# A router in 16-bit halves: transposes and logits of the gate moved to float16 and bfloat16, one pipeline step later

## The chip, the cores and the metric

The kernel runs on one core of a Trainium2 chip. The metric is the device time of one execution in microseconds (us). The core has TensorE (PE, with its weight loads as PEld), VectorE (DVE), ScalarE (ACT), GpSimd (POOL) and the DMA queues; SP only issues DMAs. Each engine runs its own list of instructions in order, and they wait for one another by semaphores.

## The reference

2048 rows of 512 values pass through two mixtures of experts, each with a layer norm ahead of it and a residual around it. The first takes its weights from the context and its expert from the row's token id; the second has a router of 32 experts of which each row takes eight.

```python
def _L0_xattn_ref(hidden_states, token_ids, Wg, Wu, Wd):
    expert_ids = jnp.minimum(tid // tokens_per_expert, E - 1)          # E = 4
    for e in range(E):
        g = jax.nn.silu(jnp.einsum('bsd,fd->bsf', hidden_states, Wg[e]))
        u = jnp.einsum('bsd,fd->bsf', hidden_states, Wu[e])
        y = jnp.einsum('bsf,df->bsd', g * u, Wd[e])
        out = jnp.where((expert_ids == e)[..., None], y, out)
def _moe(x, wg, w1, v1, w2):                                           # E = 32, K = 8, F = 192
    logits = x @ wg.T
    scores = jax.nn.softmax(logits, axis=-1)
    weights, idx = jax.lax.top_k(scores, K)
    weights = weights / jnp.sum(weights, axis=-1, keepdims=True)
    ...                                                                # rows sorted by expert
    h = jax.nn.silu(xs @ w1) * (xs @ v1)
    return scatter_add(h @ w2 * weights)
x = x + jnp.tanh(g_xattn[0]) * _L0_xattn_ref(_layernorm(x), itok, ctx, ctx, ctx)
x = x + jnp.tanh(g_ffn[0]) * _L0_ffn_ref(_layernorm(x), wg, w1, v1, w2)
```

## The kernel before

It has three stages. First the rows are sorted by token expert into 19 tiles of 128 rows (`XT`) and the context is transposed into `CT` as two bfloat16 parts, up to about 30 us. Then the attention stage takes the 19 tiles through a pipeline, up to about 187 us; in it the router chooses eight experts for each row. Last, DVE sorts the row-expert pairs into tiles, and the expert stage runs 148 of these from about 243 us to the end.

The change lies in the attention stage. Each engine has a `step(t)` that it runs for t = -4, -3, and so on, and in which it treats several tiles at once, each at another point of its way. The order inside `step` is the order of that engine's queue. For tile n:

- POOL gathers its rows at step n - 4 (`gather_x`, L402). DVE takes the statistics, POOL the inverse deviation (`rstd`, L394 and L396, for tile t + 2 and tile t - 2 in one go). DVE writes the normed rows `xn1` (L1012), ACT their float16 high half (L551) and POOL the low half (`low1`, L408) at step n - 2.
- PE transposes both halves at step n - 1 (`transpose_x`, L659), ACT copies them to `xT` (L536), and at step n PE makes the up product (L666, 12 matmuls). ACT takes tanh and square (L523, L530), DVE forms `gu` (L1025), ACT its bfloat16 high half (L546), DVE the low half (L1030).
- At step n + 1 PE transposes `gu` (L709), ACT copies it to `guT` (L528) and PE makes the down product (L666 again, 12 matmuls, the last thing in its step).
- At step n + 2 DVE adds the residual (`x1b`, L1002) and takes its statistics (L958, L960), POOL stores the rows (`store_x1`, L420), and DVE writes the second norm `xn2` (L1018).
- At step n + 3 ACT writes the float16 high half of `xn2` into `row` (L518) and POOL the low half (`low2`, L413). PE transposes `xn2` itself in float32 into the PSUM bank `pl` (L718), and ACT copies that to `xlT` (L541).
- At step n + 4 PE makes the 32 logits in float32 (L725), and DVE's `choose` copies them (L966) and finds the top eight (L968 to L974); ACT writes the mask `mm` (L559).
- At step n + 5 DVE's `gate` puts the weights into the row (L981 to L987), and POOL stores it to the table from which the experts' tiles are gathered (`store_row`, L428). Each of these stores waits until the one before has landed (`s_sr`).

POOL's `step` runs in the order `rstd`, `gather_x`, `store_x1`, `store_row`, `low1`, `low2`. PE's runs in the order up product, transposes of `gu`, `transpose_x`, transposes of `xn2`, logits, down product. The router's weights are transposed at step -1 into `pl` and copied by DVE to `wgT` (L997); PE waits for that copy (`s_wgc`) ahead of step 0. When the last tile's mask stands, DVE starts the sort with the counts (L1043).

Of the kernel before, what the change touches and what calls it, by code (L numbers as in the profile page):

```python
# [25 lines left out]
P = 128  # L26
# [57 lines left out]
def program(nc, x, itok, ctx4, g_x, g_f, wg, w1, v1, w2, out):  # L84
# [4 lines left out]
    with ExitStack() as ctx:  # L89
# [69 lines left out]
        xn2 = sb("xn2", [P, 2, D])  # L159
        row_w = sb("row_w", [P, X_RING, ROW // 2], U32)  # L160
        row = row_w[:, :, :].bitcast(FP16)
        xlT = sb("xlT", [P, D])
        wg_sb = sb("wg_sb", [E, D])
        wgT = sb("wgT", [P, KD, E])
        logit = sb("logit", [P, E])
        top = sb("top", [P, K])
        ntop = sb("ntop", [P, 1])
# [73 lines left out]
        py = [bank[5], bank[6]]  # L241
        pc = bank[2:6] + bank[0:2]
        pl = bank[6]
        th_ = [tg, bank[7][:, :].bitcast(BF16)]
        pg = bank[7]

# [41 lines left out]
        def x_rounds(eng, step):  # L288
            for t in range(-4, X_PEEL):
                step(At(None, t))  # L290
            with eng.Fori(0, X_LOOP) as i:
                for c in range(X_PEEL, X_PEEL + X_RING):
                    step(At(i, c, X_RING))
            for t in range(X_PEEL + X_LOOP * X_RING, XT + 5):
                step(At(None, t))

        def in_x(t):
            return t.i is not None or 0 <= t.c < XT
# [77 lines left out]
        def _(pool):  # L376
# [54 lines left out]
            def step(t, looped):  # L431
                if looped or in_x(t.plus(2)) or in_x(t.plus(-2)):
                    rstd(t, looped)
                if looped or in_x(t.plus(4)):
                    gather_x(t.plus(4))
                if in_x(t.plus(-2)):
                    store_x1(t.plus(-2))
                if in_x(t.plus(-5)):
                    store_row(t.plus(-5))
                if looped or in_x(t.plus(2)):  # L440
                    low1(t.plus(2))
                if in_x(t.plus(-3)):
                    low2(t.plus(-3))
# [1 line left out]
            pool.wait_ge(s_xready, 1)  # L445

            pool.wait_ge(s_zeroed, 64)
            for t in range(-4, XT + 5):
                step(At(None, t), X_PEEL <= t < X_PEEL + X_LOOP * X_RING)

            for t in range(XT, X_PEEL + X_LOOP * X_RING + 4):
# [47 lines left out]
        def _(act):  # L499
# [8 lines left out]
                    act.activation(CT[:, e, 0, n % KD], pc[n % len(pc)][:, :], ACT.Copy).then_inc(s_chi, 1)  # L508

            def step(t):  # L510
                u, v, a, w, b = (t.plus(k) for k in (-2, -1, -3, -4, 2))
                if t.c < 0:
                    context_high(t.c + XE)
                if in_x(a):


                    act.wait_ge(s_xn2, a.plus(1).n)
                    act.activation(row[:, a.mod(X_RING), 0:D], xn2[:, a.mod(2)], ACT.Copy).then_inc(s_hi2, 1)  # L518
                if in_x(t):

                    act.wait_ge(s_mm1, t.plus(1).n)
                    at_least(act, s_gu, t.n)
                    act.activation(th[:, :], pu[t.mod(2)][:, :], ACT.Tanh, scale=0.5).then_inc(s_th, 1)  # L523
                if in_x(v):

                    act.wait_ge(s_tg, v.plus(1).n)
                    at_least(act, s_mm2, v.n)
                    act.activation(guT[:, :], tg, ACT.Copy).then_inc(s_tge, 1)  # L528
                if in_x(t):
                    act.activation(sq[:, :], pu[t.mod(2)][:, :], ACT.Square).then_inc(s_sq, 1)  # L530
                if in_x(t.plus(1)):

                    y = t.plus(1)
                    act.wait_ge(s_tx, y.plus(1).n)
                    at_least(act, s_mm1, y.plus(-1).n)
                    act.activation(xT[:, y.mod(2)], tp[y.mod(2)], ACT.Copy).then_inc(s_txe, 1)  # L536
                if in_x(a):

                    act.wait_ge(s_tl, a.plus(1).n)
                    at_least(act, s_lg, a.n)  # L540
                    act.activation(xlT[:, :], pl[:, :], ACT.Copy).then_inc(s_tle, 1)  # L541
                if in_x(t):

                    act.wait_ge(s_gu, t.plus(1).n)
                    at_least(act, s_tg, t.plus(-1).n)
                    act.activation(guhl[:, t.mod(2), 0:D], gu[:, :], ACT.Copy).then_inc(s_ghi, 1)  # L546
                if in_x(b):

                    act.wait_ge(s_xn1, b.plus(1).n)
                    at_least(act, s_tx, b.plus(-1).n)  # L550
                    act.activation(xhl[:, b.mod(2), 0:D], xn1[:, :], ACT.Copy).then_inc(s_hi1, 1)  # L551
                if in_x(w):

                    act.wait_ge(s_nt, w.plus(1).n)
                    at_least(act, s_exm, w.n)
                    act.activation(ex[:, :], logit[:, :], ACT.Exp, bias=ntop[:, 0:1]).then_inc(s_ex, 1)

                    act.wait_ge(s_ch, w.plus(1).n)
                    act.activation(mm[:, :, dyn(w.n, 1)].rearrange("p e a -> p (e a)"), chosen[:, :], ACT.Copy,  # L559
                                   scale=x_ok[:, dyn(w.n, 1)]).then_inc(s_mm, 1)  # L560
# [61 lines left out]
        def _(pe):  # L622
# [56 lines left out]
                return lambda w, k: CT[:, dyn(e, 1), w, k].rearrange("p a d -> p (a d)")  # L679

            def step(t):
                v, a, w = t.plus(-1), t.plus(-3), t.plus(-4)
                if t.c < 0:
                    context_transposed(t.c + XE)
                    if t.c == -XE:
                        x_list_made()
                if t.c == -1:
                    router_transposed()

                    pe.wait_ge(s_chi, XE * KD - 5)  # L690
                    pe.wait_ge(s_clo, XE * KD - 5)
                if t.c == 0 and t.i is None:

                    pe.wait_ge(s_chi, XE * KD)
                    pe.wait_ge(s_clo, XE * KD)
                    pe.wait_ge(s_xexp, 1)
                    pe.wait_ge(s_wgc, 1)
                if in_x(t):

                    ctx_ = context_of(t)  # L700
                    pe.wait_ge(s_txe, t.plus(1).n)
                    at_least(pe, s_gu, t.plus(-1).n)
                    three(pu[t.mod(2)][:, :], xT[:, t.mod(2)], ctx_, True, True).then_inc(s_mm1, 1)
                if in_x(v):

                    pe.wait_ge(s_glo, v.plus(1).n)
                    at_least(pe, s_tge, v.n)
                    for c in range(2 * KD):
                        last = pe.transpose(tg[:, c * P:(c + 1) * P], guhl[:, v.mod(2), c * P:(c + 1) * P], id_b[:, :])  # L709
                    last.then_inc(s_tg, 1)  # L710
                if in_x(t.plus(1)):
                    transpose_x(t.plus(1))
                if in_x(a):

                    pe.wait_ge(s_xn2, a.plus(1).n)
                    at_least(pe, s_tle, a.n)
                    for k in range(KD):
                        last = pe.transpose(pl[:, k * P:(k + 1) * P], xn2[:, a.mod(2), k * P:(k + 1) * P], id_f[:, :])  # L718
                    last.then_inc(s_tl, 1)
                if in_x(w):  # L720

                    pe.wait_ge(s_tle, w.plus(1).n)
                    at_least(pe, s_lc, w.n)
                    for k in range(KD):
                        last = pe.matmul(pg[:, 0:E], xlT[:, k * P:(k + 1) * P], wgT[:, k], start=(k == 0), stop=(k == KD - 1))  # L725
                    last.then_inc(s_lg, 1)
                if in_x(v):

                    ctx_ = context_of(v)
                    pe.wait_ge(s_tge, v.plus(1).n)  # L730
                    at_least(pe, s_x1, v.n)
                    three(py[0][:, :], guT, ctx_, True, True).then_inc(s_mm2, 1)
# [105 lines left out]
        def _(dve):  # L838
# [123 lines left out]
            def choose(t):  # L962

                n = t.plus(1).n
                dve.wait_ge(s_lg, n)
                dve.tensor_copy(logit[:, :], pg[:, 0:E]).then_inc(s_lc, 1)  # L966
                hold(dve, s_lc, n)
                dve.max(top[:, :], logit[:, :]).then_inc(s_top, 1)  # L968
                dve.wait_ge(s_top, n)
# [19 lines left out]
                    .then_inc(s_g, 1)  # L989

            def step(t):
                u, w, b, z = (t.plus(k) for k in (-2, -4, 2, 3))
                if t.c < 0:
                    context_low(t.c + XE)
                if t.c == -1:
                    dve.wait_ge(s_wgt, 1)
                    dve.tensor_copy(wgT[:, :, :].rearrange("p k e -> p (k e)"), pl[:, 0:KD * E]).then_inc(s_wgc, 1)  # L997
                if in_x(u):

                    dve.wait_ge(s_mm2, u.plus(1).n)  # L1000
# [2 lines left out]
                        .then_inc(s_x1, 1)  # L1003
                    dve.wait_ge(s_x1, u.plus(1).n)
                    stats(u, x1b[:, u.mod(2)], st2, 1, s_st2, s_mv2)
                if in_x(t.plus(-5)):
                    gate(t.plus(-5))
                if in_x(b):

                    dve.wait_ge(s_rs, t.plus(3).n)  # L1010
# [2 lines left out]
                if in_x(u):  # L1013

                    dve.wait_ge(s_rs, t.plus(3).n)
                    at_least(dve, s_lo2, u.plus(-1).n)
                    at_least(dve, s_tl, u.plus(-1).n)
                    dve.tensor_scalar(xn2[:, u.mod(2)], x1b[:, u.mod(2)], mv[:, 1, 0:1], rs[:, 1:2], ALU.subtract, ALU.mult)\  # L1018
                        .then_inc(s_xn2, 1)
                if in_x(t):  # L1020
# [197 lines left out]
```

## Time and profile before

| What | us |
|---|---|
| median of 3 runs | 820.02 |
| lowest and highest | 816.3 and 820.08 |
| profiled execution | 815.58 |
| its span, first to last instruction | 813.8 |
| busy in the span: PE / DVE / POOL / ACT | 734.5 / 559.8 / 529.1 / 418.2 |

The span is read in its stages, as the stage that the change touches is a fifth of it. Inside that stage a start-to-start distance says more than a share of busy time: matmuls overlap, so PE counts as busy where it only waits a little. In a timeline row stand the start, the duration (of all instructions that the row merges), the engine, the line, the operation, what it writes and reads, and in square brackets the engine's idle time ahead of it with what ended that.

### The profile page before, as it was taken

What the parts mean: (1) busy time and instruction counts of PE and PEld (TensorE: products, weight loads), DVE (VectorE), ACT (ScalarE), POOL (GpSimd) and SP (SyncE); (2) the same over time, 40 slices, a digit from 0 to 9 for tenths busy, and PEclk for the clock granted to TensorE, in tenths of its full rate; (3) what the DMA queues carried; (4) which work ended last, traced back from release to release, by engine and by line L of the source; (5) the groups of instructions that cost most, each with busy time, mean ns of one, the idle gap of its engine ahead of it and who ended that gap; (6) DMA issues with size and microseconds to landing.
All of it is one profiled execution on the core that took longest, in us unless ns stands there. A gap on an engine that the chain in (4) does not pass through costs nothing.

```text
span 813.8 us, 24778 instructions
## 1 busy us (share of the span) xinstructions
PE 734.5 (90%) x5432; PEld 462.3 (57%) x5433; DVE 559.8 (69%) x1909; ACT 418.2 (51%) x983; POOL 529.1 (65%) x459
## 2 busy tenths in 40 slices
PE   4799999972579999999999999999999999999993
PEld 4446665652345665666655666666566656656662
DVE  7567888888975767666756666666677666676641
ACT  3467777752644554445545554444455455544431
POOL 2468888882024766767676676677667766667773
PEclk9999999985789999999999999999999999999998
DMA  7822332231027999999899998999999999988885
GB/s 268 242 66 78 109 120 101 97 119 42 1 93 192 214 221 206 243 220 216 199 240 241 205 214 200 211 219 251 223 211 223 230 240 209 213 207 197 156 147 91
DMA packets 85313, 145.96 MB, mean 179 GB/s; under 512 B 8960, under 2 KB 41728, under 8 KB 85280
## 3 DMA queue, kind: packets, MB, share of 16 engines
q0 software_dynamic: 38592, 98.25, 55.5%
q1 hardware_dynamic: 46688, 47.34, 18.0%
q8 instruction: 13, 0.21, 0.1%
q14 instruction: 20, 0.16, 0.1%
HBM read 94.32 MB, written 51.23 MB: 179 GB/s over the span
## 4 chain that ended last, share of the span: by engine, by line
PE 58%; issue 4%; ACT 2%; DVE 1%; DVEq 1%; ACTq 1%; DMA 1%; POOL 0%; POOLq 0%
PE bank L666 31%; PE bank L772 7%; PE bank L803 4%; PE bank L808 3%; PE bank L805 3%; PE bank L807 3%; PE bank L804 3%; PE bank L793 3%; ACT wsp L568 2%; DMA out_rows<-cstage,s_i 1%; DVEq L319 1%; DVE guT L1164 0%; DVE wsp L1141 0%; ACTq L568 0%; ACTq L319 0%
## 5 line engine op out<-in xcount | busy, mean ns | idle before, releaser
L474 POOL DMA_INDIRECT out_rows<-cstage,s_i x148 | 240.6, 1626 | 123.3 <-ACT s_i L576 49.9
L666 PE MATMUL bank<-wsp,xT 128*128 x1776 | 312.9, 326 | 6.6 <-issue 5.5
L666 PEld LDWEIGHTS bank<-wsp,xT 128*128 128x128 f16 x1776 | 167.7, 98 | 103.4 <-issue 8.3
L463 POOL DMA_INDIRECT xg<-table,g_i x152 | 151.6, 997 | 98.2 <-DVE g_i L1134 43.1
L1175 DVE SCALAR_TENSOR_TENSOR th<-sil,gw,bank 128x192 f32<-128x192 f32 x148 | 61.2, 413 | 185.2 <-ACT sil L583 178.6
L583 ACT ACTIVATE sil<-bank 128x192 f32<-128x192 f32 x148 | 48.4, 327 | 154.4 <-PE bank L666 148.4
L588 ACT ACTIVATE guhl<-th 128x192 bf16<-128x192 f32 x148 | 53.6, 362 | 110.3 <-DVE th L1175 110.3
L1148 DVE COPY xT<-bank 128x1024 f16<-128x1024 f16 x150 | 102.6, 684 | 4.2 <-PE bank L772 4.2
L575 ACT ACTIVATE cstage<-bank 128x512 f32<-128x512 f32 x148 | 87.2, 589 | 28.4 <-PE bank L808 28.4
L1141 DVE TENSOR_TENSOR wsp<-wst,wsp (+1 forms) x160 | 99.0, 684 | 0.2
L772 PE MATMUL bank<-id_h,xg 128*128 128x128 f16 x1200 | 91.5, 219 | 2.2 <-DMA xg<-table,g_i 2.2
L568 ACT ACTIVATE wsp<-wst (+1 forms) x160 | 92.5, 618 | 1.1
L772 PEld LDWEIGHTS bank<-id_h,xg 128*128 128x128 f16 x1200 | 79.5, 98 | 22.3 <-issue 2.2
L803 PE MATMUL bank<-wsp,guT 128*128 x148 | 56.2, 380 | 10.0 <-DVE guT L1164 9.8
L666 PE MATMUL bank<-CT,xT 128*128 x228 | 53.9, 387 | 4.1 <-issue 2.3
L793 PEld LDWEIGHTS bank<-id_b,guhl 128*128 128x128 bf16 x444 | 37.2, 98 | 34.7
L804 PE MATMUL bank<-wsp,guT 128*128 x148 | 56.1, 379 | 0.0
L805 PE MATMUL bank<-wsp,guT 128*128 x148 | 56.1, 379 | 0.0
L807 PE MATMUL bank<-wsp,guT 128*128 x148 | 56.1, 379 | 0.0
L808 PE MATMUL bank<-wsp,guT 128*128 x148 | 56.1, 379 | 0.0
L1164 DVE COPY guT<-bank 128x384 bf16<-128x384 bf16 x148 | 51.9, 351 | 5.6 <-PE bank L793 5.5
L666 PE MATMUL bank<-CT,guT 128*128 x228 | 52.4, 379 | 1.7 <-ACT guT L528 1.7
(220 smaller groups left out, 1025.8 us busy)
## 6 DMA issues: line engine op xcount, KB each, us to landing
wst<-in_L_ffn_w SPq DMA_DIRECT2D x32, 384.0 KB
wst<-in_L_ffn_v SPq DMA_DIRECT2D x32, 384.0 KB
wst<-in_L_ffn_w SPq DMA_DIRECT2D x32, 256.0 KB
wst<-in_L_ffn_w SPq DMA_DIRECT2D x64, 128.0 KB
cstage<-in_ctx SPq DMA_DIRECT2D x4, 1024.0 KB, 6.9
xg<-table,g_i POOLq DMA_INDIRECT x152, 5.5
out_rows<-cstage,s_i POOLq DMA_INDIRECT x148
table<-zero_row SPq DMA_DIRECT2D x4, 272.0 KB, 10.7
```

The lines of the kernel that those rows point to most:

```text
L463: pool.indirect_dma_start(hrow_w[:, r], None, table, bass.IndirectOffsetOnAxis(ap=g_i[:, r:r + 1], axis=0))\
L474: pool.indirect_dma_start(out, bass.IndirectOffsetOnAxis(ap=s_i[:, r:r + 1], axis=0), ysb[:, r], None, compute_op=ALU.add).then_inc(s_add[ ...
L568: act.activation(wsp[:, dyn(e % SLOTS, 1), 0, at], wst[:, dyn(e % 2, 1), at], ACT.Copy).then_inc(s_whi, 1)
L575: act.activation(ysb[:, t.mod(4)], py[t.mod(2)][:, :], ACT.Copy).then_inc(s_y, 1)
L666: mm_ = pe.matmul(dst, lhs[:, (part * KD + k) * P:(part * KD + k + 1) * P], weights(w, k), start=first and k == 0 and (part, w) == (0, 0), ...
L772: last = pe.transpose(tp[b][:, c * P:(c + 1) * P], hrow[:, t.mod(4), c * P:(c + 1) * P], id_h[:, :])
L803: pe.matmul(py[b][:, :], a, w2_(P, 0, 0), start=True, stop=False)
L804: pe.matmul(py[b][:, :], a, w2_(P, 1, 0), start=False, stop=False)
L805: pe.matmul(py[b][:, :], lo, w2_(P, 0, 0), start=False, stop=False)
L807: pe.matmul(py[b][:, :], c, w2_(P, 0, 1), start=False, stop=False)
L1141: dve.tensor_tensor(wsp[:, dyn(e % SLOTS, 1), 1, at], wst[:, dyn(e % 2, 1), at], wsp[:, dyn(e % SLOTS, 1), 0, at], ALU.subtract).then_inc( ...
L1148: dve.tensor_copy(hT[:, b], tp[b]).then_inc(s_hte, 1)
```

## The change

The router reads `row`, the two float16 halves of the normed row, in place of `xn2`. `row` holds both halves only after `low2`, so PE's transposes wait for `s_lo2` and stand one step later, at n + 4; the copy to `xlT`, the logits, the choice, the gate and the row store follow one step later each, and the stage has one step more. The transposes are eight of float16 in place of four of float32. `xlT` has 1024 float16 values a row in place of 512 of float32. The router's weights are split into three bfloat16 parts, side by side, so the logits are eight matmuls of 96 columns, and DVE's copy of the logits becomes a sum over the three parts. `xn2` has no longer to wait for the transposes.

```diff
-        xlT = sb("xlT", [P, D])
+        xlT = sb("xlT", [P, 2 * D], FP16)
-        wgT = sb("wgT", [P, KD, E])
+        wg_rest = sb("wg_rest", [P, KD, E])
+        wgT = sb("wgT", [P, KD, 3, E], BF16)
+        plh = bank[6][:, :].bitcast(FP16)
-            for t in range(X_PEEL + X_LOOP * X_RING, XT + 5):
+            for t in range(X_PEEL + X_LOOP * X_RING, XT + 6):
...
-                if in_x(t.plus(-5)):
-                    store_row(t.plus(-5))
+                if in_x(t.plus(-6)):
+                    store_row(t.plus(-6))
...
-                u, v, a, w, b = (t.plus(k) for k in (-2, -1, -3, -4, 2))
+                u, v, a, f, w, b = (t.plus(k) for k in (-2, -1, -3, -4, -5, 2))
-                if in_x(a):
-                    act.wait_ge(s_tl, a.plus(1).n)
-                    at_least(act, s_lg, a.n)
-                    act.activation(xlT[:, :], pl[:, :], ACT.Copy).then_inc(s_tle, 1)
+                if in_x(f):
+                    act.wait_ge(s_tl, f.plus(1).n)
+                    at_least(act, s_lg, f.n)
+                    act.activation(xlT[:, :], plh, ACT.Copy).then_inc(s_tle, 1)
...
-                v, a, w = t.plus(-1), t.plus(-3), t.plus(-4)
+                v, a, w = t.plus(-1), t.plus(-4), t.plus(-5)
-                    pe.wait_ge(s_xn2, a.plus(1).n)
+                    pe.wait_ge(s_lo2, a.plus(1).n)
                     at_least(pe, s_tle, a.n)
-                    for k in range(KD):
-                        last = pe.transpose(pl[:, k * P:(k + 1) * P], xn2[:, a.mod(2), k * P:(k + 1) * P], id_f[:, :])
+                    for c in range(2 * KD):
+                        last = pe.transpose(plh[:, c * P:(c + 1) * P], row[:, a.mod(X_RING), c * P:(c + 1) * P], id_h[:, :])
...
-                    for k in range(KD):
-                        last = pe.matmul(pg[:, 0:E], xlT[:, k * P:(k + 1) * P], wgT[:, k], start=(k == 0), stop=(k == KD - 1))
+                    for c in range(2 * KD):
+                        last = pe.matmul(pg[:, 0:3 * E], xlT[:, c * P:(c + 1) * P], wgT[:, c % KD].rearrange("p h e -> p (h e)"),
+                                         start=(c == 0), stop=(c == 2 * KD - 1))
...
-                dve.tensor_copy(logit[:, :], pg[:, 0:E]).then_inc(s_lc, 1)
+                dve.tensor_reduce(logit[:, :], pg[:, 0:3 * E].rearrange("p (h e) -> p e h", h=3), AX, ALU.add).then_inc(s_lc, 1)
...
-                u, w, b, z = (t.plus(k) for k in (-2, -4, 2, 3))
+                u, w, b, z = (t.plus(k) for k in (-2, -5, 2, 3))
-                    dve.tensor_copy(wgT[:, :, :].rearrange("p k e -> p (k e)"), pl[:, 0:KD * E]).then_inc(s_wgc, 1)
+                    wg_in = pl[:, 0:KD * E].rearrange("p (k e) -> p k e", k=KD)
+                    alone(s, dve.tensor_copy(wgT[:, :, 0], wg_in))
+                    alone(s, dve.tensor_tensor(wg_rest[:, :, :], wg_in, wgT[:, :, 0], ALU.subtract))
+                    alone(s, dve.tensor_copy(wgT[:, :, 1], wg_rest[:, :, :]))
+                    dve.tensor_tensor(wgT[:, :, 2], wg_rest[:, :, :], wgT[:, :, 1], ALU.subtract).then_inc(s_wgc, 1)
-                if in_x(t.plus(-5)):
-                    gate(t.plus(-5))
+                if in_x(t.plus(-6)):
+                    gate(t.plus(-6))
...
-                    at_least(dve, s_tl, u.plus(-1).n)
```

## Rows read from the trace of the kernel before

**Rows 1.** Busy us (instructions) of each engine by stretch, granted clock, DMA share, GB/s

```profile
122.00:165.00 43.00, 42.69 (x292) 25.43 (x291) 36.52 (x113) 31.86 (x59) 37.29 (x42) 1.00 0.30 105
...
178.00:187.50 9.50, 4.55 (x20) 4.31 (x20) 7.72 (x33) 3.44 (x9) 6.26 (x6) 0.53 0.24 89
```

**Rows 2.** Timeline of one step in the loop: PE's matmuls and transposes

```profile
95.99 2.75 PE L666 MATMUL bank<-CT,xT 128*128 x12
...
98.58 0.61 PE L709 MATMUL bank<-id_b,guhl 128*128 128x128 bf16 x8
...
99.47 0.61 PE L718 MATMUL bank<-id_f,xn 128*128 128x128 f32 x4
...
99.91 0.98 PE L725 MATMUL bank<-wgT,xlT 128*128 128x32 f32 x8
...
100.73 2.75 PE L666 MATMUL bank<-CT,guT 128*128 x12
...
103.32 2.75 PE L666 MATMUL bank<-CT,xT 128*128 x12
```

**Rows 3.** Timeline of POOL in the same step

```profile
99.77 0.24 POOL L394 TENSOR_SCALAR ve<-mv 128x2 f32<-128x2 f32 x1
...
103.96 0.97 POOL L428 DMA_INDIRECT table<-row_w,x_to  x1 [0.30 <-issue]
104.94 1.18 POOL L408 TENSOR_TENSOR xhl<-xn,xhl 128x512 f16<-128x512 f32 x1
106.06 1.17 POOL L413 TENSOR_TENSOR row_w<-xn,row_w 128x512 f16<-128x512 f32 x1
107.20 0.23 POOL L394 TENSOR_SCALAR ve<-mv 128x2 f32<-128x2 f32 x1
```

**Rows 4.** Timeline of ACT and DVE in two steps of the loop

```profile
100.85 0.55 DVE L1012 TENSOR_SCALAR xn<-xg,mv,rs 128x512 f32<-128x512 f32 x1 [0.33 <-POOL rs L396]
101.56 0.63 ACT L541 ACTIVATE xlT<-bank 128x512 f32<-128x512 f32 x1
102.49 0.63 ACT L546 ACTIVATE guhl<-gu 128x512 bf16<-128x512 f32 x1 [0.30 <-DVE gu L1025]
...
160.04 1.04 ACT L536 ACTIVATE xT<-bank 128x1024 f16<-128x1024 f16 x1
...
162.20 0.63 ACT L546 ACTIVATE guhl<-gu 128x512 bf16<-128x512 f32 x1 [0.63 <-DVE gu L1025]
```

**Rows 5.** Timeline of DVE and PE ahead of step 0

```profile
30.58 0.28 DVE L997 COPY wgT<-bank 128x128 f32<-128x128 f32 x1
...
31.97 4.32 PE L666 MATMUL bank<-CT,xT 128*128 x12 [2.33 <-issue]
```

**Rows 6.** Timeline of POOL, PE and DVE in the last steps of the stage

```profile
180.48 0.97 POOL L428 DMA_INDIRECT table<-row_w,x_to  x1 [0.30 <-issue]
...
182.60 0.18 DVE L966 COPY logit<-bank 128x32 f32<-128x32 f32 x1
...
182.93 1.89 PE L725 MATMUL bank<-wgT,xlT 128*128 128x32 f32 x8 [0.96 <-DVE logit L966]
...
183.63 0.19 DVE L974 TENSOR_TENSOR chosen<-left,logit 128x32 f32<-128x32 f32 x1
183.86 0.19 DVE L981 SCALAR_TENSOR_TENSOR exm<-ex,chosen 128x32 f32<-128x32 f32 x1
...
184.55 0.99 POOL L428 DMA_INDIRECT table<-row_w,x_to  x1 [1.92 <-DMA table<-row_w,x_to]
...
185.57 1.16 POOL L413 TENSOR_TENSOR row_w<-xn,row_w 128x512 f16<-128x512 f32 x1
185.77 1.02 DVE L974 TENSOR_TENSOR chosen<-left,logit 128x32 f32<-128x32 f32 x1
186.82 0.19 DVE L981 SCALAR_TENSOR_TENSOR exm<-ex,chosen 128x32 f32<-128x32 f32 x1
...
187.47 0.78 DVE L1043 TENSOR_REDUCE m_cnts<-mm 128x32 f32<-128x608 f32 x1
```

More of the change, by code:

```diff
@@ L447, in _ @@
             pool.wait_ge(s_zeroed, 64)
-            for t in range(-4, XT + 5):
+            for t in range(-4, XT + 6):
                 step(At(None, t), X_PEEL <= t < X_PEEL + X_LOOP * X_RING)
```

## The prediction

> **What bounds the kernel now.** I read the busy time by stretch first, to find the stage that the change touches, and then, inside one of its steps, the timelines of PE, POOL, DVE and ACT. The attention stage runs 19 tiles in a pipeline from about 32 to 187 us. In the stretch from 122 to 165 us PE counts as busy all but 0.3 us at a granted clock of 1.00, that is 2.4 GHz, and POOL 37.29 of 43 us [rows 1]. By this view PE is the bound and a lighter PE step should pay. The step itself says otherwise. PE's step is 103.32 - 95.99 = 7.33 us from one start of the up products (L666) to the next [rows 2]. POOL's step in the same stretch is 107.20 - 99.77 = 7.43 us, and it has no hole: low1 (L408) ends at 106.12, low2 (L413) runs to 107.23 and the next step's first instruction stands at 107.20 [rows 3]. The idle that POOL has is 0.30 us of "issue" ahead of a DMA, time that its own queue takes [rows 3]. So from the first step that has all seven POOL instructions (t = 5) on, POOL is full and 0.10 us slower per step than PE. PE could be faster only until it has used up its lead over POOL: PE's transposes of xhl (L659) wait for low1.
>
> **PE's step, part by part.** In rows 2 the 16 transposes of L709 and L659 take 99.47 - 98.58 = 0.89, so eight take 0.44. The four float32 transposes (L718) take 99.91 - 99.47 = 0.44, and the float32 logits (L725) 100.73 - 99.91 = 0.82. The change puts eight 16-bit transposes (0.44) in place of the first and eight matmuls of 96 columns with 16-bit operands in place of the second. An operation like these eight isn't in the trace; the nearest rows are the transposes of 128 columns, so 0.44 at most, and 0 at least. I take 0.44. PE's step falls by 0.38 to 6.95 us.
>
> **What it is worth.** Nothing in the steps t = 5 to 17, since POOL issues there what it issued before: the row store (L428) is only that of the tile before, and low2, the gather, the store of x1 and the inverse deviation stay. POOL's step remains 7.43. The PE saving becomes a wait. Two things are new on that path. The transposes now read row, not xn2, and so wait for low2, which is the last instruction of POOL's step: PE, which used to go on after low1, goes on after low2, 107.23 - 106.12 = 1.11 us later [rows 3]. Against that it has 0.45 for L659 and 0.38 from the lighter matmuls, so the down products start 1.11 - 0.45 - 0.38 = 0.28 us later against POOL. And the copy of xlT on ACT (L541) moves 1024 instead of 512 values a row: 0.63 becomes the 1.04 of L536, which has that form [rows 4], so +0.41. Queued behind it on ACT stands the high half of gu (L546), for which DVE's L1030 waits. ACT is thus 0.28 + 0.41 = 0.69 later there; its idle before L546 was 0.63 [rows 4], so 0.06 is left over, and DVE has 0.33 idle ahead of L1012, where it waits for POOL [rows 4]. That is the cover; without it the cost is in the second rival. The logits' reduction on DVE instead of a copy adds 0.07 by L1043 (0.78 for 608 columns, so about 0.07 for 64 more) [rows 6]; the same 0.33 hides it. The wait of xn2 for the transposes that goes away was met long before.
>
> **Ahead of the loop: +0.9.** The router weights' copy L997 (0.28, ends 30.86) is what step 0 of PE waits for: after it comes the load of the expert number and 1.11 us later, at 31.97, the first product [rows 5]. No other work stands in between, so its time is on the path. It becomes four dependent DVE instructions of 128 columns. A dependent one starts 186.82 - 186.79 = 0.03 after the end of the one before [rows 6]. So 4 x 0.28 + 3 x 0.03 = 1.21, which is 0.93 more; I take +0.9. Two of the four read SBUF alone and may be shorter, though hardly below the 0.18 that L966 takes for 32 columns [rows 6]: 4 x 0.18 + 0.09 - 0.28 = +0.5 is the low end. The high end is 1.7, if a subtraction meets a POOL instruction as L974 did (1.02 instead of 0.19) [rows 6]. The first steps wait on each other from PE through ACT and DVE, so it carries on to POOL. The moved start of the router (one step later) and the first row store (t = 6 instead of 5) shift which early step is long; I count them at nothing, give or take the 0.33 that DVE has idle in a step [rows 4].
>
> **Behind the loop: +5.6.** Here the change adds a whole dependency. What ends this stage is the choice of the last tile, after which DVE starts the sort with L1043 at 187.47 [rows 6]. Before, the last tile's transposes need only xn2 and its logits stand at 182.93 [rows 6]. Now they need low2 of tile 18. POOL's order puts a row store ahead of it, and this store waits for the landing of the store before: L428 at 180.48, the next at 184.55, then low2 from 185.57 to 186.73 [rows 6]. The store is that of tile 15 now and not 16, but the pair is in the same place, so I leave low2 at 186.73. From there, one behind the other: transposes of tile 18; logits of tile 17, which are queued behind them on PE; the copy L541, which waits for those as xlT is one buffer; logits of tile 18; choice; gate. PE's clock is low in this stretch, 0.53 on the mean [rows 1], and L725 takes 1.89 [rows 6] against 0.98 [rows 2], a factor of 1.93. Eight transposes cost 0.44 x 1.93 = 0.85, each set of logits 0.61 x 1.93 = 1.18 up to its last result (0.61 is the duration of eight in rows 2), the copy 1.04, four handovers of 0.04 about 0.16: 4.41, so 191.14. The choice takes 183.86 - 182.60 = 1.26, and 0.07 for the reduction; the gate 187.47 - 186.82 = 0.65 [rows 6]. L1043 starts at 193.12, 5.65 later; I take +5.6. Everything behind it, sort and experts, hangs on L1043. The last row stores come later too, but are read only by the expert stage, from about 235 us on.
>
> At the full clock (2.4 GHz) the three PE pieces cost 1.66 instead of 3.21, and this term is +4.1. I stay with the low level (1.2 GHz), as PE stands idle between these pieces just as it did ahead of the L725 that took 1.89 [rows 6].
>
> L974 took 1.02 beside low2 and 0.19 one tile earlier [rows 6]. I take the short form, as low2 is over when the last choice runs; with one such stall the term is +6.5. The Trainium skill ("SBUF — State Buffer", Who interferes with whom) has it that a DVE instruction with two SBUF inputs and a GpSimd instruction that reads SBUF shut each other out; the row agrees.
>
> **Sum.** 0.9 + 0 + 5.6 = +6.5 us. On the profiled execution (815.58 us, span 813.8) that is 822.1. It was the fastest of the executions known; the median of the runs is 820.02, so the forecast for it is 826.5. By the ends of the terms (0.5 + 4.1 to 1.7 + 6.5): 824.6 to 828.2.
>
> **Rivals.** (1) Not slower: PE does set the step, since POOL's 7.43 can give way. This decides itself at POOL's step: only if it falls below 7.33 does PE's 0.38 show. Full, it is 13 x 0.38 = 4.9 us, and 0.9 + 5.6 - 4.9 = +1.6, or 821.6. For it: PE counts as busy all the time by the stretch view [rows 1]. Against it: POOL's instructions lie end to end, and none is removed. The Trainium skill ("Trainium Kernel Development and Optimization", Performance Expectations) warns that matmul busy time is a bad measure, since matmuls are pipelined; the trace agrees, as PE reads busy in 42.69 of 43 us while POOL's longer step paces it. (2) Slower still: the new wait on low2 and the longer copy close a loop through ACT, DVE and POOL. In an earlier step the idle before L546 was 0.30 and not 0.63 [rows 4]; then 0.69 - 0.30 = 0.39 a step, 13 x 0.39 = 5.1, in all +11.6, or 831.6. DVE's 0.33 speaks against it. (3) The change doesn't do what it says: the eight 96-column matmuls are no cheaper than the 0.82 they replace. PE's step with the new wait is then 6.95 + 0.38 = 7.33, still under POOL's, so the time is that of the forecast.
>
> **How the numbers follow.** Forecast (with rival 3) 0.70, rival (1) 0.17, rival (2) 0.10, something else on the fast side 0.03. The runs of before lie 3.8 us apart, about 0.5%, which is also what a measurement of this kernel can tell from no change, 4.1 us. The range takes in the first rival with some scatter below it and nearly the second: 820.5 to 831. Slower by over 0.5% (above 824.1): most of the forecast and rival (2), 0.70. Within 0.5%: rival (1) and the low part of the forecast, 0.25. Faster: 0.05.
>
> **What would show it.** Right: POOL's step still about 7.4 between 75 and 165 us, PE now idle ahead of the transposes that write plh with low2 as releaser; first product at about 32.9; the last low2 ahead of the last transposes, and L1043 some 6 us later. Wrong: POOL's steps at 7.0 to 7.3 (rival 1) or over 7.6 (rival 2); a store ahead of the last low2 that doesn't wait, which would take up to 1.9 us off the last term.

## The result and the profile after

The changed kernel takes 825.79 us (median, 825.2 to 828.25) against 818.85 of the kernel before; the ratio is 1.011, interval 1.0083 to 1.0137, so it is slower, by about 1%. The two medians, of four runs each, lie 6.94 apart. A second set of runs of the same file gave 1.0116 (1.0095 to 1.0137), with medians of 827.02 and 817.67, 9.35 apart. The profiled execution took 828.25 us (span 825.5).

The forecast of 826.5 lies close to that, but in part by luck, as two errors offset each other. The rise of 6.5 was added to a median of three runs, 820.02, that lay high: further sets of runs of the kernel before have medians of 817.4 to 818.9. And the rise was too small: 0.011 x 818.85 is 9.0 us, by the interval 6.8 to 11.2. So there is something to look for.

POOL and PE first, by stretch; columns as in [rows 1]. Line numbers are from here on those of each kernel's own file. Kernel after:

```profile
122.00:165.00 43.00, 40.10 (x327) 23.30 (x326) 36.26 (x109) 33.57 (x59) 37.78 (x41) 1.00 0.33 112
185.00:198.20 13.20, 4.19 (x41) 3.54 (x40) 8.97 (x41) 6.25 (x13) 6.95 (x7) 0.55 0.22 84
```

PE has shed work (42.69 to 40.10 of 43 us) and POOL is a little fuller (37.29 to 37.78). Timeline of one PE step after, as in [rows 2]:

```profile
94.94 0.61 PE L711 MATMUL bank<-id_b,guhl 128*128 128x128 bf16 x8
95.39 0.61 PE L661 MATMUL bank<-id_h,xhl 128*128 128x128 f16 x8
96.45 0.62 PE L720 MATMUL bank<-id_h,row_w 128*128 128x128 f16 x8 [0.45 <-POOL row_w L415]
96.90 0.50 PE L727 MATMUL bank<-wgT,xlT 128*128 128x96 bf16 x8
97.24 2.75 PE L668 MATMUL bank<-CT,guT 128*128 x12
```

The router's transposes (L720) wait for low2 (L415), as forecast, and the logits take 97.24 - 96.90 = 0.34, less than the 0.44 taken. Timeline of POOL and of DVE in the same step, after:

```profile
96.66 0.72 POOL L398 TENSOR_TENSOR rs<-ve,power 128x2 f32<-128x2 f32 x1
...
100.51 1.06 POOL L430 DMA_INDIRECT table<-row_w,x_to  x1 [0.30 <-issue]
...
104.14 0.73 POOL L398 TENSOR_TENSOR rs<-ve,power 128x2 f32<-128x2 f32 x1
```

```profile
97.42 0.55 DVE L1019 TENSOR_SCALAR xn<-xg,mv,rs 128x512 f32<-128x512 f32 x1 [0.32 <-POOL rs L398]
...
98.94 0.25 DVE L969 TENSOR_REDUCE logit<-bank 128x32 f32<-128x96 f32 x1
...
100.03 0.68 DVE L1036 TENSOR_TENSOR guhl<-gu,guhl 128x512 bf16<-128x512 f32 x1
```

POOL's step is 104.14 - 96.66 = 7.48 us and not 7.43 or less: its row store takes 1.06, where it took 0.97 [rows 3]. DVE's reduction takes 0.25 instead of 0.18, the sum forecast, and DVE's idle of 0.32 ahead of L1019 still stands. The last tile of the loop shows a bigger thing. Timeline of POOL, DVE and PE there, after:

```profile
174.37 0.97 POOL L430 DMA_INDIRECT table<-row_w,x_to  x1 [0.30 <-issue]
175.35 1.17 POOL L415 TENSOR_TENSOR row_w<-xn,row_w 128x512 f16<-128x512 f32 x1
179.00 0.21 POOL L396 TENSOR_SCALAR ve<-mv 128x2 f32<-128x2 f32 x1 [2.48 <-DVE mv L963]
...
174.75 2.33 DVE L1036 TENSOR_TENSOR guhl<-gu,guhl 128x512 bf16<-128x512 f32 x1
...
177.14 0.62 PE L711 MATMUL bank<-id_b,guhl 128*128 128x128 bf16 x8 [1.73 <-DVE guhl L1036]
```

DVE's low half of gu starts at 174.75 and takes 2.33 us instead of 0.69: it ends only after POOL's low2 (176.52). I call such an instruction held. POOL then waits 2.48 us for DVE, and PE 1.73. Timeline of the split of the weights ahead of the loop and of the end of the stage, after:

```profile
32.63 0.28 DVE L1001 CAST wgT<-bank 128x128 bf16<-128x128 f32 x1
32.94 0.29 DVE L1002 TENSOR_TENSOR wg_rest<-bank,wgT 128x128 f32<-128x128 f32 x1
33.27 0.23 DVE L1003 CAST wgT<-wg_rest 128x128 bf16<-128x128 f32 x1
33.53 0.29 DVE L1004 TENSOR_TENSOR wgT<-wg_rest,wgT 128x128 bf16<-128x128 f32 x1
...
190.36 0.99 POOL L430 DMA_INDIRECT table<-row_w,x_to  x1 [1.41 <-DMA table<-row_w,x_to]
191.38 1.16 POOL L415 TENSOR_TENSOR row_w<-xn,row_w 128x512 f16<-128x512 f32 x1
...
192.60 1.04 PE L720 MATMUL bank<-id_h,row_w 128*128 128x128 f16 x8 [1.92 <-POOL row_w L415]
193.43 0.85 PE L727 MATMUL bank<-wgT,xlT 128*128 128x96 bf16 x8
...
194.37 1.02 ACT L543 ACTIVATE xlT<-bank 128x1024 f16<-128x1024 f16 x1 [1.38 <-PE bank L727]
...
195.45 0.82 PE L727 MATMUL bank<-wgT,xlT 128*128 128x96 bf16 x8 [1.18 <-ACT xlT L543]
...
196.35 0.25 DVE L969 TENSOR_REDUCE logit<-bank 128x32 f32<-128x96 f32 x1
...
197.59 0.19 DVE L984 SCALAR_TENSOR_TENSOR exm<-ex,chosen 128x32 f32<-128x32 f32 x1
...
198.23 0.78 DVE L1049 TENSOR_REDUCE m_cnts<-mm 128x32 f32<-128x608 f32 x1
```

This is the forecast's chain, link by link: low2 behind a store that waits for a landing, transposes, logits, copy, logits, choice.

For all kernels I read five points off the timelines: the first statistics of the first rows (DVE), the starts of POOL's rs in steps 1 and 18 ("tile 1" and "tile 18" in the expectations), the start of the sort (DVE's m_cnts) and the end of the span. The stretches between them, in us; the first three are called head, loop and tail below:

| kernel | first statistics to step 1 | step 1 to 18 | step 18 to sort | sort to end | ratio to before (95%) |
|---|---|---|---|---|---|
| before | 18.84 | 126.18 | 20.25 | 626.33 | 1 |
| after | 19.47 | 127.17 | 26.39 | 627.27 | 1.011 (1.0083 to 1.0137) |
| a_again | 19.59 | 127.25 | 26.42 | 628.94 | 1.0116 (1.0095 to 1.0137) |
| a_copy | 19.79 | 126.48 | 24.79 | 626.00 | 1.0041 (1.0025 to 1.0058) |
| a_early | 19.68 | 126.23 | 26.28 | 627.53 | 1.0096 (1.0075 to 1.0117) |
| a_wgc | 18.63 | 127.23 | 26.41 | 627.61 | 1.0107 (1.0081 to 1.0133) |
| a_last | 19.70 | 129.68 | 24.05 | 627.04 | 1.0112 (1.0086 to 1.0137) |
| a_pe4 | 19.95 | 127.22 | 26.84 | 627.11 | 1.0115 (1.009 to 1.0141) |
| a_ve | 20.63 | 125.55 | 27.51 | 626.89 | 1.0091 (1.0073 to 1.011) |
| a_tail | 19.01 | 126.33 | 25.09 | 626.36 | 1.0062 (1.0047 to 1.0077) |
| a_all | 19.09 | 125.24 | 24.86 | 627.65 | 1.0064 (1.0049 to 1.0078) |
| b_ve | 18.89 | 124.73 | 22.26 | 628.53 | 1.0027 (1.0011 to 1.0043) |
| b_tail | 19.04 | 126.26 | 20.14 | 626.65 | 0.9986 (0.9975 to 0.9997) |
| b_ve_tail | 19.40 | 124.81 | 22.57 | 627.62 | 1.0016 (1.0002 to 1.0031) |

The change costs about 0.6 us in the head, 1.0 in the loop and 6.1 in the tail, 7.8 together. The two outer pieces of the span move by themselves. The first statistics start between 22.20 and 25.20 us, when the first rows land: 25.20 in after and 25.00 in a_again, but 22.43 in a_last, whose work up to there is that of after, and 22.48 in a_pe4. The sort and the experts take 626.0 to 628.9 with no order by kernel. Single profiles, after's 11.7 us of span among them, are therefore read by the three columns in the middle. One piece isn't in the table at all, the part of the measured time outside the span: 1.7 to 1.8 us in every run of the kernel before for which the span is listed, 2.5 to 2.9 in the four runs of after. That is about 0.9 of the 9.0. Its cause wasn't tested; a_pe4 has 1.7 to 1.8 in all four runs, and other versions have both kinds of run.

### The profile page after: what moved, and what is told of

Read it like the earlier page. It is cut to its first block, busy times and chain, and to the rows that moved or that the text cites. A ratio compares the mean times of both kernels' runs of the same rounds, so it can differ in the third digit from the quotient of the medians.

```text
span 825.5 us, 24939 instructions
## 1 busy us (share of the span) xinstructions
PE 727.2 (88%) x5508; PEld 450.8 (55%) x5509; DVE 563.5 (68%) x1912; ACT 426.5 (52%) x983; POOL 529.7 (64%) x459
## 4 chain that ended last, share of the span: by engine, by line
PE 57%; issue 3%; ACT 2%; DVEq 1%; DVE 1%; ACTq 1%; DMA 1%; POOL 0%; POOLq 0%
PE bank L668 31%; PE bank L775 7%; PE bank L806 4%; PE bank L811 3%; PE bank L808 3%; PE bank L810 3%; PE bank L807 3%; PE bank L796 3%; ACT wsp L570 2%; DMA out_rows<-cstage,s_i 1%; DVEq L321 1%; DVE wsp L1147 0%; DVE guT L1170 0%; ACTq L570 0%; ACTq L321 0%
```

## Experiments

**Theory and rivals.** Theory: POOL's step sets the loop; DVE's reduction, 0.07 us longer, pushes DVE's low half of gu onto POOL's row store, which makes the store 0.08 longer and the step 0.07, and at the last tile past the point where it is held until low2 ends. Rivals: PE sets the loop; the later start and the longer copy cost; the differences are chance.

**a_again**, the changed kernel unchanged, as control.

> The changed kernel once more, beside the kernel before on the same chip. In its first profile four places cost time against before: the weights' split ahead of step 0 (0.9 us), POOL's step of 7.48 instead of 7.41 us in the loop (about 0.8 in all), DVE's L1036 held for 2.33 us at the last tile (1.7), and the chain behind the last low2 (4.4). If these are the change's own, they are there again and the median is 7 to 9 us above before. The late landing of the first rows (the first statistics at 25.2 instead of 22.2 us) is expected to be chance and to differ here.

Measured 827.02 us, ratio 1.0116. Step 7.48, store 1.05, the held instruction (2.34) and the tail of 26.42 are all there again, so they belong to the kernel. The late first statistics came again too (25.00); that this is chance is shown by a_last and a_pe4, which start at 22.43 and 22.48.

**a_copy**, the copy in place of the reduction (logits of the first weight part alone):

```diff
-dve.tensor_reduce(logit[:, :], pg[:, 0:3 * E].rearrange("p (h e) -> p e h", h=3), AX, ALU.add)
+dve.tensor_copy(logit[:, :], pg[:, 0:E])
```

> The changed kernel with the sum over the three parts of the logits taken away: DVE copies the first 32 of the 96 columns instead (so the logits are those of the first weight part alone). That takes 0.07 us from DVE's step. Theory, that the reduction pushes DVE's two-input subtraction L1036 under POOL's row store and low2: L430 goes from 1.05 back to 0.97, POOL's step from 7.48 to 7.41, the 2.33 us of the last L1036 to 0.69, in all 0.8 + 1.7 = 2.5 us faster than the changed kernel. Rival, that 0.07 us on DVE is hidden by its idle 0.33: no difference, and the 1.05 and the 2.33 stay.

Measured 820.94, ratio 1.0041. Row store and low half of gu in the view by tile (count: min/median/max ns, first and last start), of after and then of a_copy:

```profile
L430 POOL DMA_INDIRECT table<-row_w,x_to x19: 958/1050/1361, 85.2 to 201.3; - x19
...
L1036 DVE TENSOR_TENSOR guhl<-gu,guhl x19: 681/685/2335, 42.5 to 174.7; 128x512 bf16<-128x512 f32 x19
```

```profile
L430 POOL DMA_INDIRECT table<-row_w,x_to x19: 958/989/1305, 83.6 to 197.6; - x19
...
L1036 DVE TENSOR_TENSOR guhl<-gu,guhl x19: 681/684/693, 41.0 to 172.5; 128x512 bf16<-128x512 f32 x19
```

With 0.07 us less on DVE the longest low half falls from 2335 to 693 ns and the store's median from 1050 to 989. The loop is 0.77 shorter than in a_again and the tail 1.63, together 2.4: the theory's size. The median fell by more, 6.1 us. Of the rest 0.7 lies outside the span, by the medians of the runs, and 3.0 in the two outer pieces. These move by up to 3 us from profile to profile, but here chance isn't the only candidate: this kernel leaves out two of the three weight parts, so some rows may get other experts, and whether that shortens the expert stage wasn't tested. What the reduction costs is therefore read from the loop and the tail.

**a_early**, the reduction moved up in DVE's step:

```diff
                     dve.tensor_scalar(xn1[:, :], xg[:, b.mod(X_RING)], mv[:, 0, 0:1], rs[:, 0:1], ALU.subtract, ALU.mult).then_inc(s_xn1, 1)
+                if in_x(w):
+                    dve.wait_ge(s_lg, w.plus(1).n)
+                    dve.tensor_reduce(logit[:, :], pg[:, 0:3 * E].rearrange("p (h e) -> p e h", h=3), AX, ALU.add).then_inc(s_lc, 1)
                 if in_x(u):
...
             def choose(t):
...
-                dve.wait_ge(s_lg, n)
-                dve.tensor_reduce(logit[:, :], pg[:, 0:3 * E].rearrange("p (h e) -> p e h", h=3), AX, ALU.add).then_inc(s_lc, 1)
```

> The changed kernel with the reduction over the three weight parts moved up in VectorE's step, from behind the product gu to between the two normalisations xn, where its input has long been ready; nothing is left out. Theory that the reduction costs by where it pushes the low half of gu: the wait of 0.15 us between the reduction and the maximum falls away, the low half starts about as early as before the change, the row store is back at 0.97 to 1.0 us instead of 1.05, GpSimd's step at 7.41 instead of 7.48, and the low half of the last tile takes 0.7 instead of 2.34 us; GpSimd's tile 1 to tile 18 takes 126.4 and from there to the start of the sort 24.8, together 2.4 less than in the changed kernel, about 824.6 us, ratio to before 1.008 to 1.009. Rival that 0.07 us more of VectorE work costs wherever it stands: 7.48, 2.34 and 827.0 as in the changed kernel.

Measured 825.62, ratio 1.0096. The loop falls to 126.23, as expected: the wait of 0.15 us behind the reduction is gone, so the low half starts earlier. The tail doesn't: 26.28 instead of 24.8. Timeline of DVE and of POOL at the last tile of a_early:

```profile
172.17 1.90 DVE L975 TENSOR_TENSOR chosen<-left,logit 128x32 f32<-128x32 f32 x1
174.00 0.68 DVE L1037 TENSOR_TENSOR guhl<-gu,guhl 128x512 bf16<-128x512 f32 x1
```

```profile
171.86 0.97 POOL L430 DMA_INDIRECT table<-row_w,x_to  x1 [0.30 <-issue]
172.85 1.16 POOL L415 TENSOR_TENSOR row_w<-xn,row_w 128x512 f16<-128x512 f32 x1
```

Now the little instruction ahead of it, `chosen`, which also reads two SBUF operands, is held until low2 ends. So the place in DVE's step decides, but the stall wasn't removed, only passed on.

**b_ve and a_ve**, the addition `ve` moved from POOL to DVE (ahead of the gate), in the kernel before and in the changed one:

```diff
...
-                pool.tensor_scalar(ve[:, :], mv[:, :, 1], EPS, None, ALU.add).then_inc(s_ve, 1)
...
+                    dve.tensor_scalar(ve[:, :], mv[:, :, 1], EPS, None, ALU.add).then_inc(s_ve, 1)
```

> The kernel before with one of POOL's seven instructions moved to DVE: the addition of epsilon (L394, 0.23 us and the wait behind it, 0.31 of POOL's step). Theory, that POOL sets the step of the loop at 7.41 with PE close below at 7.33: the step becomes PE's 7.33, 13 x 0.08 = 1.0 us faster, and perhaps 0.5 more in the first and last steps. Rival, that PE sets the step: 7.33 before and after, 0.

> The changed kernel with the addition of epsilon moved from POOL to DVE. Theory, that POOL sets the step: it falls from 7.48 by 0.31 to about 7.17, as PE's 6.95 lies below; 13 x 0.31 = 4.0 us faster than the changed kernel. Against the kernel before with the same move the step is then shorter by 7.33 - 7.17 = 0.16. Rival, that PE (or the new wait of PE on low2) sets the step: no difference.

b_ve: 819.62, ratio 1.0027. The loop is 1.45 shorter, as expected from POOL's step falling to PE's 7.33: from 134.39 to 156.38 PE's up products start 7.33 apart, and its timeline shows no wait from 120 to 165 us. Most row stores take 1.29 (median), as POOL comes to them earlier, while DVE's low half still runs. At the last tile L1030 is held for 2.32 us: the tail is 2.0 longer, and nothing is won. a_ve: 824.79, ratio 1.0091. The loop is 1.7 shorter than in a_again, where 4.0 were expected: with PE at 6.95, POOL should have gone down to 7.17 and went to 7.37 (mean of steps 13 to 17), its median store being 1.09 and several 1.36. PE still waits there 0.28 to 0.43 a step for low2, so POOL, with the stores that DVE delays, paces this loop; in b_ve PE does. In the profile of a_ve head and tail are each about 1.1 longer than in a_again; why wasn't tested.

**a_pe4**, four more transposes a step on PE:

```diff
-for c in range(2 * KD):
+for c in [0, 1, 2, 3] + list(range(2 * KD)):
```

> The changed kernel with four more router transposes in every step (the first four chunks twice, the same data), about 0.2 us more of TensorE per tile. Theory that GpSimd's step of 7.48 sets the loop and TensorE needs 6.95: no change in the loop, 0.2 to 0.4 in the tail, 827.0 to 827.6. Rival that TensorE sets the step: 0.2 us in each of 15 steps, about 830.

Measured 826.38, ratio 1.0115; loop 127.22, tail 26.84. The router's transposes in it (timeline of PE):

```profile
109.19 0.84 PE L720 MATMUL bank<-id_h,row_w 128*128 128x128 f16 x12 [0.23 <-POOL row_w L415]
```

The 0.22 us more went into the wait for low2, which shrank from 0.45 to 0.23. PE isn't the bound of the changed loop.

**a_wgc**, the split at the end of DVE's step, and PE waiting for it only at the first router transposes:

```diff
-                    pe.wait_ge(s_wgc, 1)
+                    if a.i is None and a.c == 0:
+                        pe.wait_ge(s_wgc, 1)
...
```

> The changed kernel with TensorE's wait for the split weights moved from ahead of the first product to the first router transposes, and VectorE's four instructions of the split moved to the end of its step -1. Theory that the split stands in the chain to the first product: the first product starts about 1.1 us after VectorE's last low part of the context instead of 2.3, and everything behind is 1.0 to 1.3 us earlier, so about 825.8 us, ratio to before about 1.010; no less, since the split then still stands once in VectorE's step -1, whose statistics come before it. Rival that the start is set by the landing of the first rows, and the split is covered: no change, 827.0.

Measured 825.71, ratio 1.0107. The first product starts 1.06 us after the last low part of the context (30.54 to 31.60) instead of 2.22 (32.71 to 34.93), and the stretch to step 1 is 18.63, 0.8 to 1.3 less than in after, a_again, a_last and a_pe4. So the split stood in the chain. In the ratio alone this isn't to be seen, as it is smaller than the interval.

**a_last**, the row store behind the low halves:

```diff
-                if in_x(t.plus(-6)):
-                    store_row(t.plus(-6))
                 if looped or in_x(t.plus(2)):
                     low1(t.plus(2))
                 if in_x(t.plus(-3)):
                     low2(t.plus(-3))
+                if in_x(t.plus(-6)):
+                    store_row(t.plus(-6))
```

> The changed kernel with GpSimd's row store behind the two low halves of its step instead of ahead of them. Theory: the last low2 no longer waits for the last-but-one store's landing (1.41 us in the profile of the changed kernel), so the chain from GpSimd's tile 18 to the start of the sort is about 1.4 shorter, and the low halves meet VectorE's low half of gu at another place, worth between -1 and +2 in the loop; 825 to 828 us. Rival that the tail is set by the stores themselves, not by the low half and the router behind it: the tail stays at 26.4.

Measured 826.03, ratio 1.0112: nothing gained on balance. The tail falls by 2.4 (the low half of the last tile isn't held, and the wait for the landing is gone), and the loop is 2.4 longer. POOL's low1 in a_last, by line:

```profile
L410 POOL TENSOR_TENSOR xhl<-xn,xhl x20: 1148/1437/1447, 27.0 to 167.7; 128x512 f16<-128x512 f32 x20
```

Its median is 1437 ns against 1167 in after. Here DVE's low half starts first, and low1, which starts 0.42 us before the low half's end, is the one that grows: the same exclusion with the sides changed.

**a_tail and a_all**: a_early, a_wgc and, from step 18 on, a_last together; a_all has `ve` on DVE as well.

> The changed kernel with three repairs together: the reduction moved up between the two normalisations in VectorE's step, the wait for the split weights at the first router transposes, and GpSimd's row store behind the two low halves from tile 18 on alone (the peeled steps at the end). Theory that the costs found so far are separate terms that add: GpSimd's tile 1 to tile 18 at 126.2 to 126.4, from the first statistics to tile 1 at 18.6 instead of 19.5, from tile 18 to the start of the sort 24.0 to 24.5 instead of 26.4; together 4 us under the changed kernel, about 823, ratio to before 1.005 to 1.007. Rival that a VectorE instruction with two inputs in SBUF is only held somewhere else again: the tail stays over 25.5 and the whole within 2 us of the changed kernel.

> The same three repairs, and the addition ve moved from GpSimd to VectorE. If GpSimd's own work of 7.48 less 0.31 for ve set the step, it falls to about 7.15, above TensorE's 6.95, and the whole is 3 to 4 us under the kernel with the three repairs, about 819.5; if VectorE's added instruction makes row stores of 1.3 us again, as when ve was moved alone, the step stays at 7.3 or more and it gains less than 2.

a_tail: 822.51, ratio 1.0062, as the theory of separate terms had it. It is the best form of the whole change found, with 19.01, 126.33 and 25.09. The head is above the 18.6 expected, and the tail above the 24.0 to 24.5, since a DVE instruction is held again (timeline of DVE in a_tail, last tile):

```profile
169.26 2.31 DVE L1029 SCALAR_TENSOR_TENSOR gu<-th,sq 128x512 f32<-128x512 f32 x1
```

a_all gives 822.56, the same: the loop gains 1.1, not the 3 to 4 of the first case, and the step stays at 7.2 to 7.4.

**b_tail and b_ve_tail**, the kernel before with its row store behind low2 after the last tile, without and with `ve` on DVE:

```diff
+                late = t.i is None and t.n >= XT
-                if in_x(t.plus(-5)):
+                if not late and in_x(t.plus(-5)):
                     store_row(t.plus(-5))
                 if looped or in_x(t.plus(2)):
                     low1(t.plus(2))
                 if in_x(t.plus(-3)):
                     low2(t.plus(-3))
+                if late and in_x(t.plus(-5)):
+                    store_row(t.plus(-5))
```

> The kernel before, with GpSimd's row store behind its low half in the peeled steps after the last tile alone (tile 19 on). In its profile two VectorE instructions of the tail are held until a low half of GpSimd ends (1.91 and 1.02 us instead of 0.3 and 0.19), and the last low half waits 1.92 us for a store. Theory: with the low half ahead of the store both go, and the tail from tile 18 to the sort falls from 20.25 to 18.3 to 19.3; ratio 0.997 to 0.999. Rival: they are held by the low half at its new place: 20.25, ratio 1.

> The kernel before with the addition ve on VectorE and with the row store behind the low half in the peeled steps after the last tile. The loop should be 1.45 shorter, as with ve moved alone (124.7 from tile 1 to tile 18); the tail 22.26 as there, less 1 to 2 if the stores' place matters. Ratio 0.997 to 1.001: below 0.999 it would be the version that beats both kernels.

b_tail: 816.21, ratio 0.9986, but its tail is 20.14 against 20.25: the rival's case, as `chosen` is held at low2's new place (1.36, 1.35 and 0.65 us). An interval that ends at 0.9997, with no stretch in the profile that shows a gain, is no finding. b_ve_tail: 818.32, ratio 1.0016; the loop keeps its gain (124.81), the tail loses it (22.57). No version was found that clearly beats the kernel before; what remains of the change in the best form is mostly the longer chain behind the loop.

## Why the prediction was right, and where it was wrong

**POOL sets the loop, PE's saving is worth nothing: right for PE, but POOL's step isn't POOL's alone.** a_pe4 shows that PE isn't the bound after, and b_ve that POOL was it before, with PE's 7.33 next. PE's own work in a step fell by more than the 0.38 forecast (the 96-column matmuls take 0.34, not 0.44) and still gave nothing. Rival 1 (821.6) falls. So does rival 3, as they were cheaper, not equally dear. What the prediction took for POOL's own step is at the same time a ring through DVE. On the mean of steps 6 to 17 of the kernel before, 4.01 us pass from POOL's rs to the end of DVE's low half, 0.84 from there to the end of the row store and 2.60 to the next rs; after, it is 4.07, 0.85 and 2.60. Only DVE's part has grown, by about what the reduction adds. Before, the two limits came out equal: the store takes 0.97 at least (a_early), and with the low half 0.12 into it, it took 0.97 as well. So there was no slack for DVE.

**The new wait and the copy are covered: right.** PE's idle ahead of L720 has low2 as its releaser, the copy L543 takes 1.05, and DVE still has its 0.32 idle. a_early, which has the wait and the copy, takes 0.07 less in steps 6 to 17 than the kernel before. Rival 2 (a closed loop through ACT, steps over 7.6) falls: steps are 7.48.

**"The same 0.33 hides it": this is the step that failed.** The 0.33 is DVE's wait for POOL's rs ahead of L1012, and the reduction comes behind that, between rs and the low half; idle time ahead of it can't take up what it adds there. And DVE's low half and POOL's store exclude each other where they meet. Timeline of DVE before, to be set beside the store at 103.96 in [rows 3]:

```profile
103.40 0.68 DVE L1030 TENSOR_TENSOR guhl<-gu,guhl 128x512 bf16<-128x512 f32 x1
```

In the loop the low half ran 0.12 us into the store before the change (103.40 + 0.68 against 103.96) and runs 0.20 into it after (100.03 + 0.68 against 100.51). The store takes 0.08 longer, and steps 6 to 17 take 0.75 longer in all, 0.05 to 0.08 each. The other 0.24 of the loop's 1.0 fall into steps 1 to 5, where the router's start has moved; a_copy, without the reduction, has 0.18 of them. These early steps the prediction counted at nothing, give or take 0.33. a_early takes the overlap back to 0.07 and the store to 0.97.

**"I take the short form": wrong place.** The prediction looked for a stall in the last choice only, priced at 0.83. It came earlier, in L1036 of step 18, at 1.71 (step 18 to 19 takes 7.46 instead of 5.75). In a_copy, with the copy in place of the reduction, it is missing (step 18 to 19 takes 5.92), so the reduction set it off.

**Ahead of the loop, +0.9: right size.** The four instructions take 1.19 us to the end of the last, against 0.28, so +0.91; a_wgc gets back 0.8 to 1.3. In the stretch to step 1 after shows +0.63.

**Behind the loop, +5.6: 6.1 measured, from three errors.** The stall adds 1.71. The pair of stores ahead of the last low2 is 3.57 apart (186.79 to 190.36) and not 4.07, which is -0.50; why the landing came earlier wasn't tested. From low2's end to the sort are 5.69 us (192.54 to 198.23) instead of 6.39: the clock was low as forecast (0.55), but each set of logits took 0.82 to 0.85 and not 1.18. 5.65 + 1.71 - 0.50 - 0.70 = 6.16.

So head and tail were found where they were expected, the loop's cost was missed (0 taken, 1.0 measured), the tail was 0.5 too small, and the high median happened to make up for both. Of the 9.0 by the ratio, 7.8 are placed in the span and about 0.9 outside it; the rest is far inside the interval.

## What to carry to other kernels

An instruction that fits into idle time by the waits can still cost: look at what the engine with which it excludes itself (here POOL for DVE) is doing at the moment to which it is moved, its DMA issues included. An engine without holes isn't always busy with its own work alone: a wait for another engine can stand inside the duration of its instructions. A lighter neighbour that isn't in that chain is worth nothing. Price the end of a pipelined stage link by link: a dependency that costs nothing in the loop costs its whole chain there.

## What the runs showed of the hardware

How sharp the edge of the hold is was not expected. At the last tile, counted from the start of POOL's row store, DVE's low half of gu, which has two SBUF operands, ran freely when it started 0.30 us later (before, 170.06 against 169.76) and 0.31 (a_copy, 172.45 against 172.14). It was held until the end of low2 behind the store when it started 0.33 (b_ve_tail, 169.24 against 168.91), 0.38 (after, a_again, a_wgc, a_pe4) and 0.40 us later (b_ve, a_ve). So the kernel before stood within a few hundredths of this stall, and 0.07 us of extra work was enough. Timelines of POOL and DVE before:

```profile
169.76 0.97 POOL L428 DMA_INDIRECT table<-row_w,x_to  x1 [0.30 <-issue]
...
170.06 0.69 DVE L1030 TENSOR_TENSOR guhl<-gu,guhl 128x512 bf16<-128x512 f32 x1
...
180.77 1.91 DVE L987 TENSOR_SCALAR row_w<-exm,rden,gate_ok 128x32 f32<-128x32 f32 x1
```

The edge isn't the same for every instruction. `chosen` ran freely 0.19 us after the store's start (before, 169.95) and was held at 0.31 (a_early, 172.17); the gate's last instruction, which reads one tile and two single columns, was held already at 0.29 (before, 180.77 against 180.48) and at 0.20 (b_ve, 185.81 against 185.61). The Trainium skill ("SBUF — State Buffer", Who interferes with whom) says that a DVE instruction with two SBUF inputs contends with a GpSimd instruction that reads SBUF; the holds of 1.9 to 2.4 us up to low2's end agree. In these traces the hold begins already while the store ahead of low2 is issued.

The other way round the exclusion is as regular. Over all kernels, 139 row stores start while the low half has 0.12 us or more still to run, and each ends 0.83 to 0.87 us after the end of that low half. Overlaps of 0.12, 0.20, 0.45 and 0.51 thus go with stores of 0.97, 1.05, 1.29 and 1.36 us.
